# Rotating the order of the key stack loads against the query stack loads in an attention kernel

**Profiler page.** One profiled execution on the slowest core, in us unless ns is written; L12 is line 12 of the kernel. 1 busy time (PEld: TensorE's weight loads), 2 busy tenths in 40 slices (PEclk: granted clock), 3 DMA queues, 4 the chain that ended last, 5 costly groups with the idle time before them and its releaser, 6 DMA issues. The chain is left out here.

```text
span 2854.5 us, 43894 instructions
## 1 busy us (share of the span) xinstructions
PE 2372.0 (83%) x12790; PEld 1253.3 (44%) x12839; DVE 1596.0 (56%) x4403; ACT 1288.2 (45%) x1996; POOL 641.1 (22%) x509
## 2 busy tenths in 40 slices
PE   6948989979389999997719998589969589999965
PEld 3413444456223333333619997356646222222233
DVE  6756767535377776771600000446635478878657
ACT  4714556626326665564103332123316347767721
POOL 4530101003421111211340000454433300000022
PEclk9968999989669999998859999699989779999977
DMA  3475766256945544521655554200005865555122
GB/s 132 159 151 80 120 107 95 54 171 207 203 70 84 89 75 75 80 41 49 212 168 191 177 179 145 66 23 0 0 28 194 203 84 86 101 84 87 34 69 66
DMA packets 254898, 302.46 MB, mean 106 GB/s; under 512 B 19600, under 2 KB 217744, under 8 KB 254608
## 3 DMA queue, kind: packets, MB, share of 16 engines
q1 hardware_dynamic: 211488, 223.33, 36.4%
q10 hardware_dynamic: 40176, 68.82, 8.3%
q0 software_dynamic: 3072, 8.39, 0.9%
HBM read 200.86 MB, written 98.44 MB: 105 GB/s over the span
## 5 line engine op out<-in xcount | busy, mean ns | idle before, releaser
L909 ACT ACTIVATE core_probs<-core_t 128x1024 f32<-128x1024 f32 (+3 forms) x768 | 680.6, 912 | 429.7 <-PE core_t L832 187.0
L785 PE MATMUL core_s<-core_ks,core_qs 96*128 96x512 bf16 (+3 forms) x1536 | 531.5, 383 | 180.3 <-DMA core_ks<-qk_split 87.1
L829 PE MATMUL core_t<-core_qs,core_ks 99*128 99x512 bf16 (+3 forms) x1536 | 479.8, 359 | 12.9 <-ACT core_probs L909 7.4
L986 DVE CUSTOM_DVE_ANT_0 core_scratch<-core_s,core_add_q 128x512 f32<-128x512 f32 x512 | 342.6, 690 | 168.3 <-PE core_s L785 134.5
L785 PEld LDWEIGHTS core_s<-core_ks,core_qs 96*128 96x128 bf16 x1536 | 128.3, 98 | 671.4 <-DVE core_rowmax L989 223.2
L989 DVE TENSOR_REDUCE core_rowmax<-core_s 128x1 f32<-128x512 f32 x512 | 334.7, 688 | 84.3 <-PE core_s L785 80.2
L816 PE MATMUL core_o<-core_probs,core_vs 128*32 128x512 f32 (+3 forms) x3072 | 371.5, 556 | 0.7 <-ACT core_probs L909 0.7
L986 DVE CUSTOM_DVE_ANT_0 core_scratch<-core_s,core_ahead_q 128x128 f32<-128x128 f32 (+3 forms) x512 | 235.0, 489 | 115.1 <-PE core_s L785 105.2
L747 POOL TENSOR_TENSOR core_negrest<-core_negmax,core_negpart 8x512 f32<-8x512 f32 x48 | 55.2, 1150 | 1047.8 <-ACT core_negpart L926 1047.8
L829 PEld LDWEIGHTS core_t<-core_qs,core_ks 99*128 99x128 bf16 x1536 | 150.0, 99 | 145.1 <-ACT core_probs L909 40.5
L1568 DVE TENSOR_TENSOR moe_y<-moe_bank,moe_b 128x256 f32<-128x256 f32 x39 | 16.6, 425 | 323.7 <-PE moe_bank L1509 323.7
(11 more groups left out here) (230 smaller groups left out, 3342.2 us busy)
## 6 DMA issues: line engine op xcount, KB each, us to landing
moe_w1t<-in_moe_w ACTq DMA_DIRECT2D x39, 1024.0 KB, 4.9
qk_split<-proj_parts SPq DMA_DIRECT2D x96, 384.0 KB, 2.7
core_qs<-qk_split SPq DMA_DIRECT2D x288, 128.0 KB, 4.7
core_ks<-qk_split SPq DMA_DIRECT2D x252, 128.0 KB, 7.6
v_heads<-proj_v SPq DMA_DIRECT2D x24, 1024.0 KB, 5.0
core_vs<-v_heads SPq DMA_DIRECT2D x24, 1024.0 KB, 10.9
attn_out<-core_attn SPq DMA_DIRECT2D x24, 512.0 KB, 3.4
proj_cx<-in_ctx ACTq DMA_DIRECT2D x16, 512.0 KB, 4.5
```

Of the source, the lines that this page charges most:

```text
L785: nc.tensor.matmul(s_bank[u % 2][:, 0:n], qs[par][0:SROWS, h, i * P:(i + 1) * P], ks[par][0:SROWS, h, 0:n], start=True, stop=True).then_in ...
L829: last = nc.tensor.matmul(out, ks[par][0:MROWS, h, kt * P:(kt + 1) * P], qs[par][0:MROWS, h, c0:N], start=True, stop=not masked)
L909: nc.scalar.activation(probs[s % 2][:, 2 * pair:2 * pair + 2, c0:N], t_bank[pair][:, :, c0:N], ACT.Exp, scale=scale).then_inc(s_exp[pair], 1)
L986: nc.vector.tensor_tensor_reduce(out=scratch[u % 2][:, 0:n], in0=s_bank[u % 2][:, 0:n], in1=add, scale=1.0, scalar=-3.0e38, op0=ALU.add, o ...
```

**Old kernel.**

| | before |
|---|---|
| median of 3 runs | 2857.45 us (2856.78 to 2857.55) |
| the profiled execution, its own time | 2856.29 us |
| its span in the trace | 2854.5 us |
| TensorE products busy | 2372.0 us, 83% of the span |
| VectorE busy | 1596.0 us, 56% |
| ScalarE busy | 1288.2 us, 45% |
| GpSimd busy | 641.1 us, 22% |
| query stack loads, SyncE's queue | 288 of 128 KB, median 4.7 us from issue to landing |
| key stack loads, SyncE's queue | 252 of 128 KB, 7.6 us |
| key stack loads, ScalarE's queue | 36 of 128 KB, 13.9 us |

**Computes.**

```python
x = x + L0_attn(layernorm(x), ...)                # causal
x = x + L0_xattn(layernorm(x), ctx, ctx, mask, ...)
x = x + L0_ffn(layernorm(x), ...)
x = x + L1_attn(layernorm(x), ...)
x = x + L1_xattn(layernorm(x), ctx, ctx, ...)
x = x + L1_ffn(layernorm(x), ...)
# the core of each attention, per batch and head
scores = q @ k.T * scale                          # 512 x 512, masked in two of the three
out = softmax(scores) @ v
```

**Change tried.** The list of key row groups is rotated by three, so that the key loads go to row groups 3, 4, 5, 0, 1, 2. ScalarE's queue uses this order at the start of a core. SyncE's queue uses it for all other batches, and there each query load is followed by a key load, where before six query loads were followed by six key loads. The number, the sizes, the sources and the destinations of the loads stay as they are, and so do the waits.

```diff
 Q_REPS = [(0, 0), (1, 0), (2, 0), (3, 1), (4, 1), (5, 2)]
 K_REPS = [(0, 0), (1, 1), (2, 2), (3, 0), (4, 1), (5, 0)]
+K_ORDER = K_REPS[3:] + K_REPS[:3]
@@ SyncE
                 def load_stacks(half, b, par):
-                    stack_loads(sp, b, par, half, Q_REPS, 0, qs)
-                    stack_loads(sp, b, par, half, K_REPS, 1, ks)
+                    for q_rep, k_rep in zip(Q_REPS, K_ORDER):
+                        stack_loads(sp, b, par, half, [q_rep], 0, qs)
+                        stack_loads(sp, b, par, half, [k_rep], 1, ks)
@@ ScalarE
                 for half in range(2):
-                    stack_loads(act, 0, 0, half, K_REPS, 1, ks)
+                    stack_loads(act, 0, 0, half, K_ORDER, 1, ks)
```

**Outcome.** Change in run time: -0.58%.

The changed kernel takes 2840.54 us (median of 4 runs, 2839.5 to 2842.34), against 2857.5 us before: the ratio is 0.9942, 95% interval 0.9927 to 0.9958, or 17 us less. The span of the profiled execution falls from 2854.5 to 2838.1 us, 16.4 us less. TensorE's busy time does not move (2372.0 and 2372.2 us), nor does the number of packets (254898 in both). The time went out of waits.

What follows compares the result with a forecast made beforehand. The prediction took shared destination partitions to limit the stack loads that the core starts wait for. Gains of 4, 11 and 5 us, together 20 us, gave 2838 us, range 2828 to 2851.

Steps and rivals of the forecast that it cites:

- The place: Start of each of three attention cores: three TensorE waits for the stacks, 87.1 us; none in the steady state.
- The limit: Stack loads into 16 partitions: the destination limits the rate, 110 to 150 GB/s in the first core, 117 to 119 in the second.
- The sum: Three core starts: 4 us in the first, 11 in the second through the mask, 5 in the third; together 20 us.
- the rate of 200 GB/s: Both queues' stack loads at core starts, three groups apart: estimated 200 GB/s together; 165 would give 14 us, 240 give 26.
- Carried to the end: After the first core's first score product: VectorE's maxima set the pace, so an earlier landing carries through to the end.
- The slower side: Alternating loads on one queue might delay second-batch stacks or mask in each core: 2867 us; chance of slower 0.04.
- the 3 us for each core: Possible loss in each core if the second batch's stacks or mask come late: 3 us each, 2867 us.

**Why the prediction was right.**

The main cause of the outcome: at the start of each of the three attention cores, the query loads on one queue and the key loads on the other filled the same 16 SBUF partitions in step, over one shared path, and the two together ran at 119 GB/s (second core). With the key order rotated by three groups of 16 partitions they ran at 172 GB/s, so that TensorE's first scores, and in the second core the mask, came earlier; 16.8 us less lay in the three starts, of 16.4 us less in the span. With the rotation at the start alone the kernel took 2837.5 us, with the alternating order of SyncE's queue alone 2856.7, against 2856.9 before on the same chip.

- **The place.** It was said that the change acts at the three starts only, because the trace has three waits of TensorE for the stacks and no more. Right: with the alternation of query and key loads on SyncE's queue alone, the ratio was 1.0011 (0.9998 to 1.0024).
- **The limit.** It was read from the rates: 117 to 119 GB/s for loads into 16 partitions (the rows show 116 to 122), 354 to 389 for the value load into 128, so the destination and not the source sets the rate. Right: the same packets from the same sources ran at 172 GB/s into other groups. But the forecast's reason was that the queues then write different partitions, and that is not enough: with the key groups in the order 2, 3, 0, 1, 4, 5, four of six pairs fill different partitions, 32 apart and all below partition 64, and the kernel took 2858.3 us, none of the gain. The forecast gave no reason for a rotation by three and not by two; by its words that order should have gained too, and in this it was lucky. Nor is the distance the rule: with another order, three of whose pairs are 32 apart with partition 64 between them, the kernel took 2839.2 us.
- **The sum.** 4, 11 and 5 us were forecast for the three cores, 20 in all; 2.8, 8.5 and 5.5 were measured. These are single profiles: with the rotation at the start alone, which loads the first batch in the same way, the gains were 2.9, 6.9 and 2.8. The term that was a little too large is the rate of 200 GB/s: 24 loads, 3.15 MB, take 18.3 us at the measured 172, 8.4 less than at 118, which is what the second core gained. In the first core's trace after the change, 40 slices of the stretch from 170 to 240 us, 1.75 us each, show why:

```profile
GB/s 0 0 225 314 344 22 142 126 164 182 156 153 133 156 215 212 215 301 340 123 125 145 145 145 145 115 125 141 145 143 145 145 321 217 0 0 0 0 0 0
```

  The loads begin in the seventh slice. Up to the first scores at 192.9 us, the end of the thirteenth, half 0 (the loads for the first 8 of 16 heads) ran at 126 to 182 GB/s; half 1 behind it reached 212 to 215. The rate of 200 holds for half 1, but TensorE's first scores wait for half 0. The mask, which waits for both halves, gained 8.5 us of 11. What holds half 0 back is open: an order that keeps the neighbouring loads of the two queues apart as well gave 159 GB/s in the second core and 2839.2 us, no more. Whether it is the sources of half 0 or the beginning of the phase was not tried.
- **Carried to the end.** That an earlier landing is not lost later, because VectorE's maxima set the pace behind it, was right: behind the first score of the first core TensorE's weight loads waited 27.2 us for VectorE's maxima in the next 37 us, 39 times, before and after alike. In the first core 3.0 us were gained at the first score and 2.8 were left at the first transposed scores; in the second core it was 8.5 at the first maximum and 8.5 there.
- **The slower side.** It was feared that alternating on one queue would bring the second batch's stacks or its mask late; the 3 us for each core stood on no row. GpSimd waited 19.7 us for that mask, 19.4 before (22.0 with the alternation alone, 22.6 with the rotation alone), and TensorE had no wait for the second batch's stacks: it did not happen. In the first core those stacks did come in more slowly, at 115 to 145 GB/s against 171 to 182 before. But with the rotation at the start alone, which leaves six query loads and then six key loads on that queue, they ran at 131 to 153 there, so the alternation is not shown to be the reason.

**What to carry to other kernels.**

When two queues load at the same time into few partitions each, see that the loads that stand beside each other go to partitions that do not share a path, and check the order with the rate: here partitions 0 to 15 and 32 to 47 hindered each other, and so did 16 to 31 and 48 to 63, while groups 48 apart, or 32 apart with partition 64 between them, did not. Being different partitions is not enough, and the distance alone is no guide. Read the rate in GB/s beside the busy share, since the busy share was 1.17 at 119 GB/s and 1.16 at 172. Reordering loads pays only where somebody waits for them: the alternation in the later batches, for whose stacks the trace had no wait, was worth nothing (2856.7 us against 2856.9).

**What the runs showed of the hardware.**

The two queues together wrote 112 to 120 GB/s in the second core when their groups share a path, and 172 GB/s (153 with the rotation at the start alone, 159 with another order that keeps the queues apart) when they do not. The Trainium skill's page SBUF — State Buffer, in the section "Can I just issue two DMAs to hit both halves?", says that two concurrent transfers, one at partition 0 and one at partition 64, gain only 6% over a single one and serialise. No run here times that pair, but two queues of loads into 16 partitions each did not simply serialise: kept apart they ran at 172 GB/s, about 45% above the 119 of the same loads on a shared path.

What the second queue adds to one alone was not measured cleanly. In the first core after the change, two queues into groups that share no path ran at 126 to 182 GB/s over half 0 and at 212 to 215 over half 1. One queue alone, with the second batch's loads into the same six groups, ran at 115 to 145 in the slices from the twentieth on in the line above; in the kernel before it ran at 171 to 182 there. So half 1 was faster with two queues than either of these, and half 0 was not faster than the second.
